# Dense blocks of a four-layer graph kernel: stage 0 split into two stages, one step apart

## Chip, cores and metric

The kernel runs on one core of a Trainium2 chip. The metric is the device time of one execution in microseconds (us); three runs are shown. All data is float32.

## What is computed

Four graph layers are applied in turn to 100,000 node rows of 64 numbers, with 25,000 edges. Each layer adds something to x and takes a LayerNorm:

```python
x = _layernorm(x + _L0_gnn_ref(x, src, dst, edge_attr_32, ...))   # message MLP, segment sum, update MLP
x = _layernorm(x + _L1_gnn_ref(x, src, dst, W, b))                # segment sum of x[src], a product
x = _layernorm(x + _L2_gnn_ref(x, src, dst, gamma, beta))         # statistics over neighbours
x = _layernorm(x + _L3_gnn_ref(x, edge_index, W_edge, ...))       # edge MLP, segment max
```

A row without incoming edges goes through a simpler "dense" form of each layer: layer 0 is `relu(x @ uW1 + ub1) @ uW2 + ub2`, layer 1 only a bias, layers 2 and 3 one product. The kernel computes the dense form for all rows, and overwrites the rows that have edges at the very end.

## The kernel before

Two kinds of work run side by side.

**Dense blocks.** The 100,000 rows are 100 blocks (`BLOCKS`) of 125 x 8 rows. A block goes through four stages, `dense0` to `dense3`, one for each layer. Each engine has its own function of each name. Stage 0 on TensorE (PE): four transposes of `d_rows` into bank 1; the two first products (`w_upd_top`, `w_upd_bot`) into banks 0 and 1; then twelve output products of `d_hid` and `d_rowsT` into bank 0. ScalarE (ACT) copies the transposes to `d_rowsT` ("evacuates" them), takes the ReLU of both banks into `d_hid`, and later the square and the square root of the LayerNorm. VectorE (DVE) adds the bias out of bank 0 (`d_u`, in `from_psum`), and then does the LayerNorm: a reduction (`d_var`), a reciprocal (`d_inv`), a product (`d_x`). Stages 2 and 3 transpose the `d_x` of the stage before, evacuate, multiply by one weight, add a bias and normalise; stage 1 has no work on PE. In step n stage k handles block n-k, so each block moves on one stage a step.

**Edges.** Each layer has 25 steps (`STEPS`) of 1,000 edges, in two chains c=0 and c=1 (`layer0` to `layer3`). GpSimd (POOL) gathers rows by indirect DMA, DVE runs the segment sum as a scan (`e_agg`), and the rows with edges go from layer to layer in tables in DRAM (`edge_rows`). A layer's gathers may not start before the whole table of the layer before is stored.

**Phases.** Phase l (0 to 3) is the 25 edge steps of layer l. Phases 0 and 2 carry one dense step with each edge step, phase 1 two (one with each chain; a "half step" below), phase 3 none. One dense step stands alone before phase 0, between phases 0 and 1, and between 1 and 2. That makes 103 dense steps, n = 0 to 102: 100 blocks and a lag of 3. Most of each phase is a hardware loop; phase 2 has its first step and its last three written out.

**What sets the order.** All waits are on semaphores, and each engine runs its instructions in the order of the program. That order comes from `in_turn`: in a step each stage and each chain is a generator, and the generators listed in `order[phase]` are advanced in rounds, each up to its next `yield`. So what stands in the first piece of every generator is issued first (round 1), then the second pieces, and so on. The same table served all engines:

```python
order = {0: (3, 2, 1, "edges", 0), 1: (3, 2, "edges", 1, 0), 2: ("edges", 3, 2, 1, 0), "alone": (3, 2, 1, 0)}
```

The sync engine (SP) issues the loads and stores by its own program. `store_dense` waits for `d_x[3]` of its block. POOL's phase 3 writes the rows with edges over the dense ones (`results`), so it first waits until all dense stores have landed (`d_store, 32 * BLOCKS`).

## Time and profile before

| | |
|---|---|
| Device time, three runs | 2739.64 us median (2735.62 to 2740.27) |
| Device time of the profiled execution | 2737.12 us |
| Its span, first to last instruction | 2735.4 us |
| Mean granted TensorE clock | 0.867 of full speed |
| Busy | PE 1919.9 us (70%), DVE 1723.7 (63%), POOL 1602.1 (59%), ACT 1059.0 (39%) |
| Phase 0, loop and its like | about 90 to 825 us |
| Phase 1 | about 865 to 1600 us |
| Phase 2 | about 1615 to 2204 us |
| Phase 3 | about 2207 to 2735 us |

A share of the whole span says little here, as each phase has another limit. The phases are read apart, by the start and end times above. A granted clock of 1.00 is TensorE's upper level (2.4 GHz), 0.50 its lower one (1.2 GHz); a mean between them is a mix of both.

### The profile page before, as it was taken

What the parts mean: (1) busy time and instruction counts of PE and PEld (TensorE: products, weight loads), DVE (VectorE), ACT (ScalarE), POOL (GpSimd) and SP (SyncE); (2) the same over time, 40 slices, a digit from 0 to 9 for tenths busy, and PEclk for the clock granted to TensorE, in tenths of its full rate; (3) what the DMA queues carried; (4) which work ended last, traced back from release to release, by engine and by line L of the source; (5) the groups of instructions that cost most, each with busy time, mean ns of one, the idle gap of its engine ahead of it and who ended that gap; (6) DMA issues with size and microseconds to landing.
All of it is one profiled execution on the core that took longest, in us unless ns stands there. A gap on an engine that the chain in (4) does not pass through costs nothing.

```text
span 2735.4 us, 38837 instructions
## 1 busy us (share of the span) xinstructions
PE 1919.9 (70%) x11017; PEld 1468.3 (54%) x11017; DVE 1723.7 (63%) x3383; ACT 1059.0 (39%) x2227; POOL 1602.1 (59%) x1641
## 2 busy tenths in 40 slices
PE   1788888888887777677677666766766756556554
PEld 1566665655665555556556556666666633333332
DVE  4455545545455787787787788888888843333333
ACT  0344444444444444444444444444444311111111
POOL 4777777777776555555555423333333347777776
PEclk9899999999998999999999998888888657777777
DMA  3344333333322333333333333333333322222221
GB/s 98 59 66 67 71 73 69 73 66 70 74 66 70 94 101 94 94 101 95 93 101 97 92 91 97 90 98 101 101 100 93 94 69 72 76 68 77 76 70 51
DMA packets 300280, 226.26 MB, mean 83 GB/s; under 512 B 79958, under 2 KB 258041, under 8 KB 300153
## 3 DMA queue, kind: packets, MB, share of 16 engines
q1 hardware_dynamic: 249036, 187.54, 26.0%
q0 software_dynamic: 51200, 38.27, 7.8%
q8 instruction: 13, 0.21, 0.0%
q14 instruction: 31, 0.25, 0.0%
HBM read 155.73 MB, written 74.66 MB: 84 GB/s over the span
## 4 chain that ended last, share of the span: by engine, by line
POOL 33%; PE 27%; issue 19%; DVE 11%; ACT 7%; SPq 1%; DMA 1%; POOLq 0%; DVEq 0%; ACTq 0%
PE bank L715 15%; POOL e_rows L607 14%; POOL slot_table L611 7%; POOL out_dram L611 7%; POOL e_src L607 5%; PE bank L706 3%; ACT d_hid L856 3%; DVE d_x L1018 3%; PE bank L727 2%; DVE d_u L1027 2%; PE bank L780 2%; PE bank L728 2%; PE bank L805 1%; ACT d_sq L837 1%; DVE e_var L1012 1%
## 5 line engine op out<-in xcount | busy, mean ns | idle before, releaser
L607 POOL DMA_INDIRECT e_src<-edge_rows,source_all x600 | 592.6, 988 | 585.3 <-PE bank L780 326.6
L607 POOL DMA_INDIRECT e_rows<-in_x_dram,index_all x400 | 393.3, 983 | 154.7 <-issue 121.6
L837 ACT ACTIVATE d_sq<-d_u 125x512 f32<-125x512 f32 x400 | 246.7, 628 | 507.3 <-DVE d_u L1027 366.5
L607 POOL DMA_INDIRECT slot_wide<-slot_table,index_all x200 | 200.8, 1004 | 255.1 <-DVE source_all L1173 198.3
L1027 DVE TENSOR_TENSOR d_u<-bank,bias 125x512 f32<-125x512 f32 x300 | 201.4, 684 | 204.6 <-PE bank L715 202.0
L780 PE MATMUL bank<-ident,e_src 125*64 125x125 f32 (+1 forms) x600 | 131.7, 372 | 269.0 <-DMA e_src<-edge_rows,source_all 168.7
L1018 DVE TENSOR_TENSOR d_x<-d_u,d_inv 125x512 f32<-125x512 f32 x400 | 276.6, 692 | 13.7
L1012 DVE TENSOR_REDUCE d_var<-d_sq 125x8 f32<-125x512 f32 x400 | 256.5, 675 | 6.4 <-DMA out_dram<-d_x 4.8
L715 PE MATMUL bank<-w_out_a,d_hid 128*125 128x128 f32 x800 | 162.9, 285 | 119.4 <-ACT d_hid L856 119.4
L1094 DVE TENSOR_TENSOR_SCAN e_agg<-e_mask,e_agg,bank 64x500 f32<-64x500 f32 (+1 forms) x150 | 187.0, 1247 | 90.4 <-PE bank L824 68.1
L780 PEld LDWEIGHTS bank<-ident,e_src 125*64 125x64 f32 (+1 forms) x600 | 86.3, 164 | 293.5 <-issue 287.9
L611 POOL DMA_INDIRECT slot_table<-edge_all,index_all x200 | 207.8, 1039 | 61.0 <-issue 61.0
L611 POOL DMA_INDIRECT out_dram<-e_new,index_all x200 | 197.8, 989 | 69.7 <-issue 60.3
L715 PEld LDWEIGHTS bank<-w_out_a,d_hid 128*125 128x125 f32 x800 | 118.4, 187 | 200.4 <-ACT d_hid L856 200.4
L706 PE MATMUL bank<-ident,d_x 125*128 125x125 f32 x800 | 134.8, 324 | 127.1 <-DVE d_x L1018 127.1
L706 PE MATMUL bank<-ident,e_rows 125*128 125x125 f32 x600 | 108.2, 320 | 142.8 <-DMA e_rows<-in_x_dram,index_all 123.7
L1073 DVE TENSOR_TENSOR e_u<-bank,bias 125x512 f32<-125x512 f32 (+1 forms) x100 | 55.8, 558 | 221.8 <-PE bank L715 221.8
L849 ACT ACTIVATE d_rowsT<-bank 128x500 f32<-128x500 f32 x300 | 166.0, 579 | 60.8 <-PE bank L706 55.3
L706 PEld LDWEIGHTS bank<-ident,d_x 125*128 125x128 f32 x800 | 112.5, 170 | 136.7 <-DVE d_x L1018 74.1
L837 ACT ACTIVATE e_sq<-e_u 125x512 f32<-125x512 f32 (+1 forms) x200 | 114.9, 575 | 183.0 <-DVE e_u L1073 151.4
L840 ACT ACTIVATE d_std<-d_var,col_eps 125x8 f32<-125x8 f32 x400 | 111.3, 298 | 175.1 <-DVE d_var L1012 175.0
L706 PEld LDWEIGHTS bank<-ident,e_rows 125*128 125x128 f32 x600 | 83.6, 169 | 152.3 <-DMA e_rows<-in_x_dram,index_all 130.6
(191 smaller groups left out, 4526.8 us busy)
## 6 DMA issues: line engine op xcount, KB each, us to landing
e_mask<-same_row SPq DMA_DIRECT2D x150, 250.0 KB
edge_rows<-e_new SPq DMA_DIRECT2D x150, 224.0 KB
e_rows<-edge_rows SPq DMA_DIRECT2D x150, 224.0 KB
d_rows<-in_x_dram SPq DMA_DIRECT2D x100, 224.0 KB
out_dram<-d_x SPq DMA_DIRECT2D x100, 224.0 KB
e_mask<-forget_row SPq DMA_DIRECT2D x50, 250.0 KB
e_src<-edge_rows,source_all POOLq DMA_INDIRECT x600
e_rows<-in_x_dram,index_all POOLq DMA_INDIRECT x400
```

The source lines that it names most:

```text
L607: pool.indirect_dma_start(out=o, out_offset=None, in_=table, in_offset=bass.IndirectOffsetOnAxis(ap=idx_col, axis=0)).then_inc(s, 16)
L611: pool.indirect_dma_start(out=table, out_offset=bass.IndirectOffsetOnAxis(ap=idx_col, axis=0), in_=i, in_offset=None, bounds_check=N - 1, ...
L706: last = pe.transpose(o[:, q * P:(q + 1) * P], rows(q), ident[0:P, 0:P])
L715: last = pe.matmul(o[0:P, q * width:(q + 1) * width], a[:, q * P:(q + 1) * P], w, start=k == 0, stop=k == len(terms) - 1)
L780: last = pe.transpose(b1[0:width, q * P:(q + 1) * P], e_src[c][:, q, 0:width], ident[0:P, 0:P])
L837: act.activation(o_sq, u, ACT.Square).then_inc(squared, 1)
L840: act.activation(o_std, var, ACT.Sqrt, bias=col_eps[0:P, :], scale=1.0 / D).then_inc(stded, 1)
L849: act.activation(d_rowsT[l][:, :], b[:, 0:CE], ACT.Copy).then_inc(d_ev[l], 1)
L1012: dve.tensor_reduce(o_var, i_sq, AX.X, ALU.add).then_inc(summed, 1)
L1018: dve.tensor_tensor(o_new, u, o_inv.unsqueeze(2).to_broadcast([P, width, D]), ALU.mult).then_inc(normed, 1)
L1027: dve.tensor_tensor(d_u[l][:, :, :], b[0:P, :].rearrange("p (r d) -> p r d", d=D), bias[l][0:P, :, :], ALU.add).then_inc(d_us[l], 1)
L1094: dve.tensor_tensor_scan(o[0:rows, :], e_mask[c][0:rows, :], i, before[0:rows, CE - 1:CE], op0, op1).then_inc(scanned[c], 1)
```

## The change

Stage 0 becomes two stages. `dense0` keeps the transposes, the evacuation, the first products and the ReLU. A new `dense0_out` has the output products, the bias and the LayerNorm, and handles the block one step later. There are now five stages, so stage numbers in the tables shift by one (4, 3, 2 are what was 3, 2, 1; 1 is `dense0_out`), and the lag is four steps. `dense0_out` is first among the dense stages in `order`; ACT gets a table of its own, `act_order`, in which it stands after the evacuations of 4 and 3. The number of dense steps stays at 103, and the last stage of the last block falls into the first step of phase 3 (the entry 3 of the tables). SP stores each block one step later, and the last one after it has issued the first loads of phase 3.

```diff
-        order = {0: (3, 2, 1, "edges", 0), 1: (3, 2, "edges", 1, 0), 2: ("edges", 3, 2, 1, 0), "alone": (3, 2, 1, 0)}
-
-        def phases(eng, dense, layers, resolve=None):
+        order = {0: (1, 4, 3, 2, "edges", 0), 1: (1, 4, 3, "edges", 2, 0), 2: ("edges", 1, 4, 3, 2, 0),
+                 3: ("edges", 4), "alone": (1, 4, 3, 2, 0)}
+
+
+        act_order = {0: (4, 3, 1, 2, "edges", 0), 1: (4, 3, 1, "edges", 2, 0), 2: ("edges", 4, 3, 1, 2, 0),
+                     3: ("edges", 4), "alone": (4, 3, 1, 2, 0)}
+
+        def phases(eng, order, dense, layers, resolve=None):
...
                     if l < 3:
                         dense_step(l, base[l] + t, edges)
+                    elif isinstance(t, int):
+                        dense_step(3, base[2] + STEPS + t, edges)
                     else:
                         in_turn(*edges)
...
-                if not isinstance(n, int) or n >= 4:
-                    store_dense(n - 4)
+                if not isinstance(n, int) or n >= 5:
+                    store_dense(n - 5)
...
-            store_dense(BLOCKS - 1)
+            store_dense(BLOCKS - 2)
             store_last(2)
             all_stored(2)
             for c in range(2):
                 load(3, 0, c)
+            store_dense(BLOCKS - 1)
...
                 pe.matmul(b1[:, 0:CE], w_upd_bot[:, :], d_rowsT[0][:, :], start=True, stop=True).then_inc(d_hm, 1)
-                yield
+
+            def dense0_out(n):
                 pe.wait_ge(d_relu, n + 1)
-                products(b0, D2, ((d_hid[0], w_out_a[:, :]), (d_hid[1], w_out_b[:, :]), (d_rowsT[0], center2[:, :])), d_mm[0])
+                products(d_bank[0], D2, ((d_hid[0], w_out_a[:, :]), (d_hid[1], w_out_b[:, :]), (d_rowsT[0], center2[:, :])), d_mm[0])
+                yield
...
                 last.then_inc(d_relu, 1)
-                yield
+
+            def dense0_out(n):
                 yield from dense_norm(0, n)
...
             def dense0(n):
                 yield
-                yield
+
+            def dense0_out(n):
                 from_psum(d_bank[0], 0, n)
                 yield
                 again(dve, d_us[1], 1, n)
```

**DVE in a half step of phase 1.** Names are those of the program; the semaphore numbers tell the stage (`dense_product0`: the output products of stage 0; `dense_std3`: the square root of stage 3, the last one in both kernels; `scanned`, `tr_1`: chain 1 of the edges). Before, from the `d_x` of stage 1 to the next half step's scan:

```order
L1018 TENSOR_TENSOR d_x<-d_u,d_inv 125x512 [waits dense_inverse1]
L1027 TENSOR_TENSOR d_u<-bank,bias 125x512 [waits dense_normed0,dense_product0]
L1015 RECIPROCAL d_inv<-d_std 125x8 [waits dense_std3]
L1018 TENSOR_TENSOR d_x<-d_u,d_inv 125x512 [waits dense_inverse3]
L1015 RECIPROCAL d_inv<-d_std 125x8 [waits dense_std2]
L1018 TENSOR_TENSOR d_x<-d_u,d_inv 125x512 [waits dense_inverse2]
L1018 TENSOR_TENSOR e_new<-e_u,e_inv 125x512 [waits inv_0]
L1012 TENSOR_REDUCE d_var<-d_sq 125x8 [waits dense_squared0,dense_biased1]
L1018 TENSOR_TENSOR d_x<-d_u,d_inv 125x512 [waits dense_inverse0]
L1094 SCALAR_TENSOR_TENSOR e_agg<-e_mask,e_agg,bank 64x500 [waits scanned_0,flag_1,tr_1]
```

Now, the same place:

```order
L1029 TENSOR_TENSOR d_x<-d_u,d_inv 125x512 [waits dense_inverse1]
L1026 RECIPROCAL d_inv<-d_std 125x8 [waits dense_std3]
L1029 TENSOR_TENSOR d_x<-d_u,d_inv 125x512 [waits dense_inverse3]
L1026 RECIPROCAL d_inv<-d_std 125x8 [waits dense_std2]
L1029 TENSOR_TENSOR d_x<-d_u,d_inv 125x512 [waits dense_inverse2]
L1029 TENSOR_TENSOR e_new<-e_u,e_inv 125x512 [waits inv_0]
L1038 TENSOR_TENSOR d_u<-bank,bias 125x512 [waits dense_normed0,dense_product0]
L1106 SCALAR_TENSOR_TENSOR e_agg<-e_mask,e_agg,bank 64x500 [waits scanned_0,flag_1,tr_1]
L1053 TENSOR_TENSOR d_u<-d_x,bias 125x512 [waits dense_normed1,dense_normed0]
L1023 TENSOR_REDUCE d_var<-d_sq 125x8 [waits dense_squared0,dense_biased1]
```

The `d_u` that waits for the output products stood ahead of the last normalisations of the half step, and now stands behind them, ahead of the scan.

**PE in a step of phase 2.** `e_src`, `e_agg`, `e_rows`, `e_srcT` belong to the edges, the rest to the dense blocks. Before:

```order
L780 MATMUL bank<-ident,e_src 128x125 x8
L706 MATMUL bank<-ident,d_rows 128x125 x4
L805 MATMUL bank<-ones,e_agg 125x2 x8
L715 MATMUL bank<-w_l,d_rowsT 125x128 x4
L728 MATMUL bank<-d_rowsT,w_upd_bot 128x500
L715 MATMUL bank<-w_out_a,d_hid 125x128
...
L706 MATMUL bank<-ident,e_rows 128x125 x8
L715 MATMUL bank<-w_gamma,e_srcT 125x128 x8
```

Now:

```order
L790 MATMUL bank<-ident,e_src 128x125 x8
L723 MATMUL bank<-w_out_a,d_hid 125x128
...
L714 MATMUL bank<-ident,d_rows 128x125 x4
L815 MATMUL bank<-ones,e_agg 125x2 x8
L723 MATMUL bank<-w_l,d_rowsT 125x128 x4
L736 MATMUL bank<-d_rowsT,w_upd_bot 128x500
L714 MATMUL bank<-ident,e_rows 128x125 x8
L723 MATMUL bank<-w_gamma,e_srcT 125x128 x8
```

The twelve output products (the row with `w_out_a` and the lines left out behind it) moved from behind the first products to right behind the transposes of `e_src`, ahead of the small sums over `e_agg`.

**PE in the first step of phase 3**, which had no dense work before. Now:

```order
L790 MATMUL bank<-ident,e_src 64x125 x4
L714 MATMUL bank<-ident,d_x 128x125 x4
L833 MATMUL bank<-e_srcT,w_xj 64x500
...
L834 MATMUL bank<-e_rowsT,w_xi 64x500
L723 MATMUL bank<-w_l,d_rowsT 125x128 x4
L723 MATMUL bank<-w_l,e_rowsT 125x64
```

The rows with `d_x` and `w_l,d_rowsT` are the last block's last stage.

## Rows read from the trace of the kernel before

**Rows 1.** Busy time by stretch, one for each phase; the last four columns: clock, DMA share, GB/s.

```profile
90.00:820.00 730.00, 615.27 (x3348) 439.70 (x3346) 372.21 (x645) 323.85 (x620) 559.66 (x560) 0.92 0.36 69
865.00:1600.00 735.00, 514.79 (x3392) 424.73 (x3392) 575.59 (x1094) 334.78 (x749) 387.72 (x384) 0.94 0.36 95
1655.00:2150.00 495.00, 346.31 (x2144) 308.95 (x2144) 428.36 (x953) 223.99 (x496) 164.42 (x168) 0.83 0.37 97
2240.00:2735.00 495.00, 281.86 (x1313) 172.22 (x1312) 179.93 (x331) 92.54 (x189) 368.65 (x379) 0.74 0.27 70
```

**Rows 2.** Waits in phase 0 (90 to 820 us): us in total, times, longest.

```profile
PE bank L706 <- DMA e_rows<-in_x_dram,index_all: 114.6, 23, 8.2
POOL e_rows L607 <- issue: 114.3, 375, 0.3
```

**Rows 3.** Waits in phase 1 (865 to 1600 us).

```profile
POOL slot_wide L607 <- DVE source_all L1173: 185.7, 22, 8.8
PE bank L706 <- DVE d_x L1018: 122.2, 49, 2.5
DVE d_u L1027 <- PE bank L715: 115.2, 63, 2.4
```

**Rows 4.** The chain that ended last, through two half steps of phase 1: start, us, what.

```profile
1206.76 1.93 PE bank L706 x8
1214.65 1.25 ACT d_hid L856 x2
1215.95 2.90 PE bank L715 x24
1218.87 0.69 DVE d_u L1027
1219.71 0.69 DVE d_x L1018
1220.55 0.69 DVE d_x L1018
1236.11 1.07 PE bank L706 x8
```

**Rows 5.** Timeline of PE and of DVE at the end of that half step.

```profile
1221.37 1.07 PE L706 MATMUL bank<-ident,d_x 125*128 125x125 f32 x8 [2.54 <-DVE d_x L1018]
1224.47 1.25 DVE L1094 TENSOR_TENSOR_SCAN e_agg<-e_mask,e_agg,bank 64x500 f32<-64x500 f32 x1
```

**Rows 6.** Waits of DVE and of PE in phase 2 (1700 to 2100 us).

```profile
DVE d_u L1027 <- PE bank L715: 18.6, 24, 1.4
DVE e_agg L1094 <- PE bank L780: 9.0, 17, 0.7
PE bank L780 <- ACT e_src L904: 65.8, 17, 3.9
```

**Rows 7.** DVE timeline: the scans of two steps of phase 2, 20 steps apart.

```profile
1662.68 2.64 DVE L1094 TENSOR_TENSOR_SCAN e_agg<-e_mask,e_agg,bank 128x500 f32<-128x500 f32 x2 [0.74 <-PE bank L780]
2140.55 2.64 DVE L1094 TENSOR_TENSOR_SCAN e_agg<-e_mask,e_agg,bank 128x500 f32<-128x500 f32 x2 [0.17 <-PE bank L780]
```

**Rows 8.** Two stretches of phase 2, as in rows 1.

```profile
1835.00:1855.00 20.00, 11.96 (x94) 10.25 (x93) 18.04 (x45) 9.75 (x23) 5.57 (x7) 1.00 0.33 82
1856.00:1864.00 8.00, 8.00 (x39) 8.00 (x39) 6.60 (x18) 2.94 (x6) 5.96 (x7) 0.50 0.48 122
```

**Rows 9.** PE timeline: the same sixteen matmuls in two steps of phase 2.

```profile
1848.20 2.01 PE L715 MATMUL bank<-w_gamma,e_srcT 128*125 128x128 f32 x16 [1.14 <-ACT e_srcT L914]
2176.73 3.78 PE L715 MATMUL bank<-w_gamma,e_srcT 128*125 128x128 f32 x16 [0.86 <-ACT e_srcT L914]
```

**Rows 10.** Timeline of SP and POOL where phase 2 ends and phase 3 begins.

```profile
2203.57 0.51 SPq L354 DMA_DIRECT2D edge_rows<-e_new  x1
2206.95 0.94 POOL L607 DMA_INDIRECT e_src<-edge_rows,source_all  x1 [34.55 <-DMA edge_rows<-e_new]
2232.65 1.01 POOL L611 DMA_INDIRECT out_dram<-e_new,index_all  x1 [4.30 <-DVE e_new L1018]
```

More of the change, by code:

```diff
@@ L460, in step @@
                             store(l, t - 1, c)
-                        store_dense(n + c - 4)
+                        store_dense(n + c - 5)
                 if l == 1:
@@ L480, in _ @@
             load_dense(0)
-            for t in range(3):
+            for t in range(4):
                 step(0, t)
-            with sp.Fori(3, STEPS) as t:
+            with sp.Fori(4, STEPS) as t:
                 step(0, t)
@@ L486, in _ @@
             store_last(0)
-            store_dense(base[1] - 5)
+            store_dense(base[1] - 6)
             all_stored(0)
@@ L493, in _ @@
             store_last(1)
-            store_dense(base[2] - 5)
+            store_dense(base[2] - 6)
             load_dense(base[2])
@@ L728, in dense0 @@
                 pe.matmul(b1[:, 0:CE], w_upd_bot[:, :], d_rowsT[0][:, :], start=True, stop=True).then_inc(d_hm, 1)
+            def dense0_out(n):
+                pe.wait_ge(d_relu, n + 1)
+                products(d_bank[0], D2, ((d_hid[0], w_out_a[:, :]), (d_hid[1], w_out_b[:, :]), (d_rowsT[0], center2[:, :])), d_mm[0])
                 yield
-                pe.wait_ge(d_relu, n + 1)
-                products(b0, D2, ((d_hid[0], w_out_a[:, :]), (d_hid[1], w_out_b[:, :]), (d_rowsT[0], center2[:, :])), d_mm[0])
             def dense1(n):
@@ L827, in layer3 @@
                 products(b0, D, ((e_rowsT[c], w_l3[:, 0:D]), (e_hid[c], center2[:, 0:D])), prod[c])
-            phases(pe, (dense0, dense1, dense2, dense3), (layer0, layer1, layer2, layer3))
+            phases(pe, order, (dense0, dense0_out, dense1, dense2, dense3), (layer0, layer1, layer2, layer3))
         @block.scalar
@@ L924, in layer3 @@
                 yield from tail(3, t, c, CT)
-            phases(act, (dense0, dense1, dense2, dense3), (layer0, layer1, layer2, layer3))
+            phases(act, act_order, (dense0, dense0_out, dense1, dense2, dense3), (layer0, layer1, layer2, layer3))
         @block.vector
@@ L1173, in resolve @@
                 dve.tensor_tensor(source_row[:, at], slot_all[:, at], slot_fill[:, :], ALU.add).then_inc(src_known, 1)
-            phases(dve, (dense0, dense1, dense2, dense3), (layer0, layer1, layer2, layer3), resolve)
+            phases(dve, order, (dense0, dense0_out, dense1, dense2, dense3), (layer0, layer1, layer2, layer3), resolve)
 _INS = ['x', 'src', 'dst', 'edge_attr_32', 'L0_gnn_mW1', 'L0_gnn_mb1', 'L0_gnn_mW2', 'L0_gnn_mb2', 'L0_gnn_uW1',
```

## The prediction

> **What bounds the kernel now.** I read the busy times by stretch first, since the four phases have different limits [rows 1]. Then the waits inside phases 0 and 1, then the chain and the timelines of single steps.
>
> Phase 0 belongs to POOL: its gathers and scatters follow each other with only issue time between them (375 times 0.3 us), while PE waits for gathered rows, 114.6 us in 23 waits, about 5 us a step [rows 2]. POOL is busy 559.7 of 730 us, and the issue gaps are most of the rest [rows 1]. Phase 3 is POOL's too, 368.7 of 495 us at the same cadence [rows 1]. Neither can get shorter by moving dense work, as long as POOL is not made to wait.
>
> Phase 1 is not bound by any one engine's load. A half step takes (1236.11 - 1206.76) / 2 = 14.68 us [rows 4]. In it DVE is busy 575.6 / (735 / 14.68) = 11.5 us and PE 514.8 / 50.1 = 10.3 us [rows 1]. What sets the pace is a ring. PE's first products end, ACT takes the ReLU (1.25 us), PE makes the output products (2.90), DVE adds the bias out of bank 0 (0.69), and only then comes to the two products `d_x` of stages 3 and 2 (0.84 us apart) for which PE's next transposes wait [rows 4]. PE idles 2.54 us before these transposes [rows 5], in 49 half steps 122.2 us in all; DVE waits for PE's products up to 2.4 us a time [rows 3].
>
> Phase 2 is close to DVE's load. Twenty steps take 2140.55 - 1662.68 = 477.9 us, 23.9 each [rows 7]; DVE is busy 428.4 of 495 us [rows 1]. It waits for PE's products and for the transposes ahead of the scan 18.6 + 9.0 us in 400 us, 16.7 steps: 1.65 us a step [rows 6]. PE stands still for up to 3.9 us at the end of each step, until ACT has squared the next sources [rows 6], and the granted clock falls from 1.00 to 0.50 around the start of the next one [rows 8].
>
> **Phase 1, part by part.** PE's own order does not change here: the output products were the last piece of a half step and become the first of the next, right behind the same first products. They still wait for the same ReLU. What changes is DVE. The `d_u` of stage 0 stood ahead of the last two `d_x`, and now stands behind them and `e_new`. So while PE waits for the ReLU and makes its output products (1.25 + 2.90 us), DVE finishes the half step instead of waiting, and the transposes can start right behind the output products.
>
> Two ways to the new period. From the chain: 14.68 less the idle time of 2.54 gives 12.1. From the load: DVE's 11.5, plus about 0.2 because PE's eight transposes (1.07 us) and four more come between the last `d_x` and the scan while DVE has only `e_new` and `d_u` to do, plus about 0.3 for waits inside the chain of slot numbers (`resolve`) and at the loop's end, gives 12.0. I take 12.2. In both, DVE becomes the bound and PE has little idle time left, so its clock should hold at the 0.94 of today or above. The bounds: 11.7 (DVE's load nearly bare) and 13.4 (half of what is gained comes back). Over 48 half steps, leaving out the first and the last, which hang on the phase's ends: 48 x (14.68 - 12.2) = **-119 us**, from -143 to -61.
>
> POOL stays hidden: it waits 8.4 us in each step (185.7 / 22) for the slot numbers [rows 3]. A step of two half steps loses 5 us, so 3.4 us of cover is left. If it were gone, POOL's 29.35 - 8.4 = 20.9 us would set a step, 10.5 us a half step, below DVE's.
>
> **Phase 2.** Here PE's order does change. The output products leave the place behind the ReLU, and stand between the edge transposes and all else in the new step. DVE's `d_u` of stage 0 stands right behind the two scans. The waits of before for it vanish (they are part of the 1.65 us). The new one: when the first four edge transposes are done, the scans start and take 2.6 us [rows 7]. PE has four more transposes (half of the eight that take 1.07 or, at the slow clock, 1.93 us [rows 4]) and the 24 pieces of the output products. At the full clock that is 0.5 + 2.9 = 3.4 us, and DVE waits 0.8. At the lower clock sixteen like matmuls take 3.78 us against 2.01 [rows 9], so 24 take 5.7; 0.95 + 5.7 = 6.6 us, and DVE waits 4.0. Behind that `d_u` on DVE stand the statistics and everything else of the step, so the wait counts in full. The lower clock holds at least through part of the step's start [rows 8]. I take the middle, 2.4, and 0.5 us for the scan's own wait, as it is now. Period: 23.9 - 1.65 + 2.4 + 0.5 = 25.1 us, +1.2. Over the 22 steps that still have a full set of stages: **+26 us**, from -9 (0.8) to +62 (4.0).
>
> The page "TensorE: Matmul & The Clock Gate" of the Trainium skill, section "HAM oscillation — how this bites in real kernels", speaks against this place: bursts separated by idle time begin throttled, each one anew. By that rule the output products, now the first dense burst behind the idle time, would all run at the slow level, and the sum would have +62 in place of +26. The trace agrees so far as the clock is 0.50 for 8 us after a step's start and 1.00 in the rest [rows 8].
>
> **Ends of phases.** The lag of four instead of three puts one more dense stage into each of the last three steps of phase 2. On DVE a stage is a bias, a reduction and a `d_x`, about 2.1 us by the durations of phase 1, and part of it falls into waits: +5 us together (0 to 7). In exchange the start is lighter, which POOL hides.
>
> In phase 3 the last dense store is now late. Today POOL starts `results` at 2232.65 as soon as `e_new` is there [rows 10]. In the new order the block's last `d_x` comes just ahead of that `e_new`, itself some 1.5 us later through the added work (most of a stage's 2.1 us on DVE), and then SP has to issue two transfers (about 0.9 us) and they have to land. From the last store of phase 2 (2203.57 + 0.51) to the gather that waits for it (2206.95) took 2.9 us [rows 10]. Together about 5 us on the chain that POOL runs from there to the end, with nothing to hide it: **+5** (2 to 9). SP's loads for the second step stand behind that store; they have POOL's eight scatters as cover, each 1.0 us and an issue gap of 0.3.
>
> **Sum:** -119 + 26 + 5 + 5 = -83 us. Against the profiled execution, 2737.1 - 83 = 2654; the median of the three runs lies 2.5 above it, so 2656.
>
> **Rivals.**
> - *The clock is up in time.* The dense burst brings the clock back early in phase 2 and DVE waits near 0.8 us. For it: PE is then denser. Against: its idle time in front is no shorter. 2656 - 35 = 2621. Chance 0.14.
> - *All output products of phase 2 at the lower clock*, wait 4.0 us. For it: 0.50 over 8 us [rows 8]. 2656 + 36 = 2692. The page cited above gives this one. Chance 0.13.
> - *Phase 1 gains half.* A chain through ACT (square of stage 1, evacuation, ReLU, all in one queue) closes just above DVE's load, and a half step takes 13.4 us. 2656 + 58 = 2714. Chance 0.14.
> - *The wait only moves (slower).* In phase 1 `d_u` now heads DVE's half step, and scan, `d_u` of stage 1, evacuation and first products stand behind it. If the output products end later than the transposes let the scan start, PE's idle time goes from ahead of the transposes to ahead of the first products. At full price 2.5 us come back in each half step, phase 1 keeps its 14.68, and the +36 of the rest stand alone: 2776. It decides once 1.7 of the 2.5 us come back (83 / 48). Against it: behind the output products PE needs 1.07 us and four transposes before the scan anyway, and `d_u` takes 0.69, so it should fit. Chance 0.06.
>
> **The numbers.** My forecast has 0.52, a change that cancels out 0.01, and a range of its own of 2635 to 2675. The range to give reaches from the first rival's lower side to between the second and the third: 2605 to 2705. What this kernel's runs can tell from no change is about 0.2%, 5.5 us. Faster by more than that: 0.92; within it: 0.02; slower: 0.06.
>
> **What would show it.** Right: in phase 1 the half step is near 12.2 us, DVE is busy over 90% of it, and PE's wait for `d_x` ahead of the transposes falls from 2.5 us to a few tenths. In phase 2 a step is near 25 us, with a DVE wait for the output products right behind the scans, and the output products at different speeds. POOL's first scatter of `results` comes some 5 us later against the last gather ahead of it. Wrong: a half step over 13 us with PE idle ahead of `w_upd_top`; a step of phase 2 under 23.9; or POOL waiting for anything new in phase 0 or 1.

## The result, and the profile after

The changed kernel takes 2670.24 us (median of 3 runs, 2667.81 to 2671.87) against 2739.64 before: a ratio of 0.9749, with a 95% interval of 0.9733 to 0.9765. The forecast was 2656 with a range of 2605 to 2705. The profiled execution has a span of 2666.1 us against 2735.4, so 69.3 us less. I split it at four transfers of POOL which stand in both programs: the first gather of slot numbers, the first gather of sources in phases 2 and 3, and the first scatter of results. POOL's timeline after (start, us, what, and in brackets its idle time before and what ended it):

```profile
840.66 1.20 POOL L615 DMA_INDIRECT slot_wide<-slot_table,index_all  x1 [3.39 <-DMA slot_table<-edge_all,index_all]
1476.99 0.94 POOL L615 DMA_INDIRECT e_src<-edge_rows,source_all  x1 [32.26 <-DMA edge_rows<-e_new]
2134.98 0.94 POOL L615 DMA_INDIRECT e_src<-edge_rows,source_all  x1 [34.14 <-DMA edge_rows<-e_new]
2163.86 1.01 POOL L619 DMA_INDIRECT out_dram<-e_new,index_all  x1 [7.48 <-DMA out_dram<-d_x]
```

The first two of before (the others are in [rows 10]):

```profile
830.21 0.99 POOL L607 DMA_INDIRECT slot_wide<-slot_table,index_all  x1 [2.86 <-DMA slot_table<-edge_all,index_all]
1605.08 0.94 POOL L607 DMA_INDIRECT e_src<-edge_rows,source_all  x1 [39.43 <-DMA edge_rows<-e_new]
```

| stretch | before | after | difference | predicted |
|---|---|---|---|---|
| phase 0 (start to the slot numbers) | 830.2 | 840.7 | +10.5 | 0 |
| phase 1 | 774.9 | 636.3 | -138.5 | -119 |
| phase 2 | 601.9 | 658.0 | +56.1 | +26 +5 |
| to the first scatter of results | 25.7 | 28.9 | +3.2 | +5 |
| rest of phase 3 | 502.8 | 502.2 | -0.5 | 0 |

How exact such a stretch is can be read off the experiments below, several of which have the same program in a phase. Eight kernels with the changed kernel's phase 0 reach the slot numbers between 838.7 and 843.6 us, three with that of the kernel before between 830.2 and 833.3. Nine with the changed kernel's phase 1 take 630.9 to 639.0 us for it.

So phase 1 gave 20 us more than forecast, phase 2 took 25 more, and phase 0 took 10 that were not in the sum at all. The busy time by stretch after, against [rows 1] (PE, PEld, DVE, ACT, POOL, then clock, DMA share, GB/s):

```profile
90.00:820.00 730.00, 611.71 (x3249) 425.05 (x3249) 366.76 (x631) 314.01 (x612) 562.15 (x552) 0.93 0.34 68
870.00:1450.00 580.00, 454.55 (x3289) 375.24 (x3287) 553.04 (x1061) 329.96 (x721) 377.35 (x387) 0.99 0.43 118
1560.00:2060.00 500.00, 339.68 (x1990) 302.22 (x1989) 393.97 (x876) 195.05 (x457) 147.82 (x152) 0.74 0.34 88
```

Phase 1: DVE is busy 553 of 580 us, 95%, against 78% before, and the clock is 0.99 in place of 0.94. Phase 2: the clock went down from 0.83 to 0.74 and DVE's share from 87% to 79%. In phase 1 PE's timeline shows two half steps:

```profile
1201.10 1.07 PE L714 MATMUL bank<-ident,d_x 125*128 125x125 f32 x8 [0.74 <-DVE d_x L1029]
1212.82 1.07 PE L714 MATMUL bank<-ident,d_x 125*128 125x125 f32 x8 [0.82 <-DVE d_x L1029]
1224.77 1.07 PE L714 MATMUL bank<-ident,d_x 125*128 125x125 f32 x8 [0.74 <-DVE d_x L1029]
```

A half step is (1224.77 - 1201.10) / 2 = 11.83 us against 14.68 [rows 4], and PE's wait ahead of these transposes fell from 2.54 [rows 5] to 0.74 us. In phase 2 the same place of a step reads, on PE:

```profile
1633.89 0.65 PE L714 MATMUL bank<-ident,e_rows 125*128 125x125 f32 x4 [3.16 <-DVE e_rows L1160]
1637.60 3.77 PE L723 MATMUL bank<-w_gamma,e_srcT 128*125 128x128 f32 x16 [2.27 <-ACT e_srcT L925]
1644.67 1.90 PE L790 MATMUL bank<-ident,e_src 125*128 125x125 f32 x8 [3.30 <-ACT e_src L915]
```

and by windows of 2 us, where the clock goes:

```profile
1632.00:1634.00 2.00, 0.11 (x1) 0.11 (x2) 1.90 (x7) 2.00 (x6) 0.00 (x0) 1.00 0.00 0
1636.00:1638.00 2.00, 0.40 (x2) 0.41 (x3) 1.93 (x6) 1.55 (x4) 0.00 (x0) 0.50 0.53 170
1646.00:1648.00 2.00, 2.00 (x11) 2.00 (x10) 1.87 (x2) 0.00 (x0) 1.69 (x2) 0.50 0.80 203
1650.00:1652.00 2.00, 2.00 (x22) 2.00 (x20) 1.19 (x2) 0.85 (x2) 1.64 (x2) 1.00 0.48 120
```

PE has three idle pieces a step, 3.16, 2.27 and 3.30 us. Before, `w_gamma` took 2.01 us in 22 of the 25 steps (in the last three 3.8, as in the second row of [rows 9]). Now it stands behind two idle pieces, the clock has gone to 0.50 (1.2 GHz), and it takes 3.4 to 3.8 us in all 25. In the step shown the clock stays at 0.50 until the second half of the next step's output products. Before, the output products stood between two idle pieces, the one ahead of them here and the 1.14 us ahead of `w_gamma` [rows 9]:

```profile
1843.32 0.48 PE L715 MATMUL bank<-w_out_a,d_hid 128*125 128x128 f32 x2 [3.02 <-ACT d_hid L856]
```

DVE's waits in phase 2 (1560 to 2040 us; total, times, longest):

```profile
DVE d_u L1038 <- PE bank L723: 37.2, 18, 2.7
DVE e_u L1082 <- PE bank L723: 27.5, 38, 1.0
DVE e_agg L1106 <- PE bank L790: 14.0, 19, 0.7
```

Per step: 2.07 us for the output products, 1.5 for `e_u` (which reads `w_gamma`'s sums), 0.74 ahead of the scans. The twelve pairs of output products take 3.4 to 5.0 us together, by the step, where before they took 2.9. A step is 26.17 us ((2038.49 - 1567.50) / 18, from scan to scan) against 23.9 [rows 7].

### The profile page after: what moved, and what is told of

It is laid out like the page before. It is cut to its first block, busy times and chain, and to the rows that moved or that the text cites. A ratio compares the mean times of both kernels' runs of the same rounds, so it can differ in the third digit from the quotient of the medians.

```text
span 2666.1 us, 38897 instructions
## 1 busy us (share of the span) xinstructions
PE 1898.2 (71%) x11017; PEld 1440.8 (54%) x11017; DVE 1719.8 (65%) x3383; ACT 1048.4 (39%) x2227; POOL 1594.8 (60%) x1641
## 4 chain that ended last, share of the span: by engine, by line
POOL 35%; DVE 25%; issue 22%; PE 11%; ACT 4%; DVEq 1%; DMA 1%; SPq 1%; POOLq 0%; ACTq 0%
POOL e_rows L615 15%; POOL slot_table L619 8%; PE bank L723 8%; POOL out_dram L619 7%; DVE d_var L1023 5%; POOL e_src L615 5%; DVE d_x L1029 4%; DVE d_u L1038 4%; DVE d_u L1053 2%; DVE e_var L1023 2%; PE bank L790 2%; ACT d_sq L847 1%; DVE e_u L1078 1%; DVE d_inv L1026 1%; ACT d_rowsT L859 1%
## 5 line engine op out<-in xcount | busy, mean ns | idle before, releaser
L615 POOL DMA_INDIRECT e_src<-edge_rows,source_all x600 | 585.4, 976 | 628.8 <-PE bank L790 385.8
L615 POOL DMA_INDIRECT slot_wide<-slot_table,index_all x200 | 191.2, 956 | 145.8 <-DVE source_all L1185 88.5
L1023 DVE TENSOR_REDUCE d_var<-d_sq 125x8 f32<-125x512 f32 x400 | 262.5, 677 | 2.3 <-ACT d_sq L847 0.6
L714 PE MATMUL bank<-ident,e_rows 125*128 125x125 f32 x600 | 122.7, 349 | 187.0 <-DMA e_rows<-in_x_dram,index_all 83.1
L723 PE MATMUL bank<-w_out_a,d_hid 128*125 128x128 f32 x800 | 173.9, 302 | 78.7 <-ACT d_hid L866 78.7
L714 PEld LDWEIGHTS bank<-ident,e_rows 125*128 125x128 f32 x600 | 91.0, 183 | 217.0 <-DVE e_rows L1160 103.5
L723 PEld LDWEIGHTS bank<-w_out_a,d_hid 128*125 128x125 f32 x800 | 135.4, 212 | 121.5 <-ACT d_hid L866 121.5
L892 ACT ACTIVATE e_rowsT<-bank 128x500 f32<-128x500 f32 x100 | 57.3, 582 | 283.7 <-PE bank L790 202.8
L723 PE MATMUL bank<-w_out_b,d_hid 128*125 128x128 f32 x800 | 165.9, 292 | 0.0
L723 PE MATMUL bank<-center,d_rowsT 128*125 128x128 f32 x800 | 165.0, 291 | 0.0
```

What stands on the lines that cost most here:

```text
L615: pool.indirect_dma_start(out=o, out_offset=None, in_=table, in_offset=bass.IndirectOffsetOnAxis(ap=idx_col, axis=0)).then_inc(s, 16)
L714: last = pe.transpose(o[:, q * P:(q + 1) * P], rows(q), ident[0:P, 0:P])
L723: last = pe.matmul(o[0:P, q * width:(q + 1) * width], a[:, q * P:(q + 1) * P], w, start=k == 0, stop=k == len(terms) - 1)
L892: act.activation(e_rowsT[c][:, :], e_bank[c][0][:, 0:CE], ACT.Copy).then_inc(rowsT[c], 1)
L1023: dve.tensor_reduce(o_var, i_sq, AX.X, ALU.add).then_inc(summed, 1)
```

## The experiments

There are twelve more kernels. Each ratio is against runs of the kernel before that were made beside it (medians from 2738.31 to 2741.75 us). Times of POOL's four transfers are used throughout to say where a difference lies. "Phase 2" of a run is the stretch of the table above: 601.9 us before, 658.0 after.

### Phase 1: what gave the 138 us

**Two kernels: DVE late without the new step, and more work on DVE.** The first is the kernel before, with one more `yield` on VectorE and ScalarE:

```diff
@@ dense0 on VectorE, and likewise ahead of dense_norm(0, n) on ScalarE
                 yield
                 yield
+                if at_phase[0] == 1:
+                    yield
                 from_psum(d_bank[0], 0, n)
```

> The kernel before, in which only the bias addition and the LayerNorm of its first dense stage, in phase 1, stand one round later on VectorE and ScalarE. TensorE's order and the step between the stages are as they were. The half step was 14.68 us, with two idle pieces of VectorE: 2.4 us before that stage's d_u, and the piece before the transposes' way back. Theory A (most of the gain of phase 1 is that VectorE no longer stands waiting for the output products, whoever's lag it is): this alone gives most of it, half step 12 to 13 us, -85 to -135 us over 50 half steps: 2605 to 2655 us. Theory B (the step between the stages is what pays, because d_x of this stage feeds the next stage's transposes and must be ready a round earlier than TensorE asks for it): TensorE's bank 0 waits for the late d_x, and the time stays within 30 us of the kernel before, 2710 to 2770 us, or above it.

Measured: 2653.84 us, ratio 0.9692 (0.9676 to 0.9708), so this small edit is faster than the whole change (0.9749). Phase 1 takes 689.5 us: -85.3 of the -138.5 come without the step between the stages. The rest is in DVE's waits (865 to 1450 us), which the changed kernel has not:

```profile
DVE d_var L1017 <- ACT d_sq L840: 33.7, 44, 0.8
DVE d_inv L1020 <- ACT d_std L843: 16.5, 45, 0.4
```

That is 1.1 us a half step: DVE adds the bias as the last thing, and must then wait for ACT's square and square root of that same tile, since its `d_x` is wanted in the next round. The step between the stages puts the scan and other stages between these links. Theory A came out, at the slow end of its range: DVE's order alone gives 62% of the gain in phase 1. Theory B did not: its 2710 us or more was far off, and the rest of the gain lies in DVE's waits for ScalarE, not in TensorE's wait for bank 0. That the step between the stages gives this rest is read from these waits (1.1 us in some 48 half steps is 53 us).

The second is the changed kernel with one instruction more:

```diff
@@ dense1 on VectorE
+                if at_phase[0] == 1:
+                    dve.tensor_tensor(spare[1][0][:, :, :], d_x[0][:, :, :], bias[1][0:P, :, :], ALU.add)
                 dve.tensor_tensor(d_u[1][:, :, :], d_x[0][:, :, :], bias[1][0:P, :, :], ALU.add).then_inc(d_us[1], 1)
```

> The changed kernel, which in phase 1 makes one more addition of d_x and a bias on VectorE for each half step, into a spare tile (0.6 us; the output stays the same). Theory A: VectorE, busy 94% of phase 1, sets its half step of 11.83 us, and the time is paid whole: +0.6 x 51 = about +30 us, 2695 to 2705 us. Theory B: what sets the half step is a chain through TensorE, ScalarE and VectorE with slack between, and VectorE's idle 6% (0.7 us a half step) takes it up: +0 to +10 us, 2670 to 2680 us.

Measured: 2697.31 us, ratio 0.9853 (0.9837 to 0.9869). Phase 1 is 662.8 us, +26.5, or 0.53 of each 0.6 us added. VectorE is the bound of phase 1 now, as the prediction had it.

**ScalarE's own order.** The change gave ScalarE a table of its own, which the prediction did not cost.

```diff
-            phases(act, act_order, (dense0, dense0_out, dense1, dense2, dense3), (layer0, layer1, layer2, layer3))
+            phases(act, order, (dense0, dense0_out, dense1, dense2, dense3), (layer0, layer1, layer2, layer3))
```

> The changed kernel, in which ScalarE takes the stages in the same order as TensorE and VectorE in place of the order of its own that the change gave it. The square of the output products' stage (0.6 us, and it waits for VectorE's d_u) then stands ahead of the evacuations of stages 4, 3 in each phase, not behind them. Theory A: in phase 1 VectorE is busy 94% of the time and the evacuations have no slack: they come 0.6 to 0.8 us later, the products behind them too, VectorE waits, and the half step goes from 11.83 to 12.2 to 12.6 us, +20 to +40 us in phase 1; 2685 to 2715 in all. Theory B: VectorE has the scan and d_u between (1.9 us), which cover the delay: within 5 us of 2670, and the order of its own is worth nothing here.

Measured: 2695.60 us, ratio 0.9840 (0.9827 to 0.9854), about 25 above the changed kernel. By the transfers: +7.8 in phase 0, +20.0 in phase 1 (656.4), 0 in phase 2. Its phase 0 ends at 848.4 us, 4.8 beyond the latest of the eight above, so most of it is real. DVE's wait in phase 1 that the changed kernel hardly has (0.2 us, once):

```profile
DVE e_u L1078 <- PE bank L723: 10.3, 45, 0.4
```

0.23 us a half step is about half of the 0.4 lost; where the other half lies I did not find. Theory A, at its lower edge. ScalarE's timelines show the mechanism:

```profile
1219.61 0.68 DVE L1038 TENSOR_TENSOR d_u<-bank,bias 125x512 f32<-125x512 f32 x1
1220.33 0.63 ACT L847 ACTIVATE d_sq<-d_u 125x512 f32<-125x512 f32 x1 [3.65 <-DVE d_u L1038]
1220.86 1.05 ACT L859 ACTIVATE d_rowsT<-bank 128x500 f32<-128x500 f32 x2
```

With one order ACT sits idle for 3.65 us until `d_u` is there, and the evacuations come behind its square. In the changed kernel they come first, 2.98 us of idle time and no square ahead of them.

### Phase 2: what took the 56 us

**Moving the two new stages one round.**

```diff
-        order = {... 2: ("edges", 1, 4, 3, 2, 0),
+        order = {... 2: ("edges", 4, 3, 1, 2, 0),
...
+        late = {2: (0, 1)}
+        def later(chain):
+            yield
+            yield from chain
...
-                        chains.append(dense[k](n - k))
+                        chain = dense[k](n - k)
+                        chains.append(later(chain) if k in late.get(phase, ()) else chain)
```

> The changed kernel, with its two new stages taken one round later within phase 2 alone (both stages on every engine; output products then stand between the transposes of d_rows and the first products of TensorE's last group, so that work stands again where TensorE now waits 3.2 us a step for VectorE's e_rows). Theory A: the missing work between the first products and the transposes of e_rows costs the step the wait and, through the clock that falls to half there, the longer w_gamma group and VectorE's new wait for it. Then the granted clock over phase 2 goes back from 0.74 to 0.8 or more, w_gamma's sixteen take 2.0 us instead of 3.8, VectorE's wait before e_u falls from 1.5 to under 0.5 us a step, and its wait before stage 0's d_u (2.1 us a step) goes too, since the sums are ready long before: a step of 26.2 us falls by 2.5 to 4 us, to 22.2 to 23.7, over some 24 steps -60 to -95 us, 2575 to 2610 us in all. Theory B: VectorE is the bound of the step and its waits move elsewhere, since the other stages' chains are as long as before: step 25 to 26 us, 2640 to 2670 us. Phases 0, 1 and 3 stay as they are by both.

Measured: 2664.63 us, ratio 0.9723 (0.9707 to 0.9740); phase 2 is 657.5 us, a step 25.8 us in the mean. Theory A's -60 to -95 us failed, but not all of the theory. `w_gamma` did come back, to 2.01 to 2.86 us in 22 of the 25 steps, in place of 3.4 to 3.8:

```profile
1667.10 2.58 PE L730 MATMUL bank<-w_gamma,e_srcT 128*125 128x128 f32 x16 [2.22 <-ACT e_srcT L932]
```

The mean clock over the phase stayed at 0.74, since it is now low elsewhere in the step, from the transposes of `e_src` into the output products. DVE's wait changed its owner:

```profile
DVE d_u L1045 <- PE bank L730: 49.1, 28, 3.2
DVE e_agg L1113 <- PE bank L797: 12.5, 19, 0.8
DVE e_u L1089 <- PE bank L730: 10.2, 19, 1.0
```

The wait ahead of `e_u` fell from 1.5 to 0.55 us a step, about as theory A had it, and that ahead of the bias additions rose from 2.07 to 2.6: the output products stand later on PE, about half of them still at the low clock, and DVE had been moved with them. So work put back ahead of `e_rows` does bring `w_gamma` back to the high clock, and this placement gains nothing by it, because the products for which DVE waits come late again.

**Spare products on PE.** Three kernels give PE work that no one needs, the output unchanged. The first makes the first products twice, one behind the other; the other two repeat stage 3's products into their own bank once VectorE has read it:

```diff
@@ dense0 on TensorE (the first of the three)
+                for _ in range(1 if at_phase[0] == 2 else 0):
+                    pe.matmul(b0[:, 0:CE], w_upd_top[:, :], d_rowsT[0][:, :], start=True, stop=True)
+                    pe.matmul(b1[:, 0:CE], w_upd_bot[:, :], d_rowsT[0][:, :], start=True, stop=True)
@@ dense_linear on TensorE (the second: (2, 2), the third: (2, 2, 3))
                 products(d_bank[l], D2, ((d_rowsT[l], w[:, :]),), d_mm[l])
+                if l == 3 and at_phase[0] == 2:
+                    for spares in (2, 2, 3):
+                        yield
+                        pe.wait_ge(d_us[3], n + 1)
+                        for _ in range(spares):
+                            for q in range(CT):
+                                pe.matmul(d_bank[3][0:P, q * D2:(q + 1) * D2], d_rowsT[3][:, q * P:(q + 1) * P], w[:, :],
+                                          start=True, stop=True)
```

> The changed kernel, which in phase 2 makes stage 0's first products twice, one behind the other, into the same banks (the output stays the same). It adds about 1.7 us of TensorE work a step just ahead of the place where TensorE idles 3.2 us and its granted clock falls to 0.5. Theory A (the clock): the idle piece shrinks to 1.5 us, the clock stays up, w_gamma's sixteen take 2.0 us instead of 3.8 and VectorE's wait before e_u (1.5 us a step) goes to 0.5; although there is more work, the step gets shorter by 0.7 to 1.5 us, -15 to -35 us in all (2635 to 2655). Theory B (the place alone): the clock doesn't follow, and the added products delay the ReLU and stage 1 by up to 1.7 us a step or are hidden: 2670 to 2710 us.

Measured: 2669.26 us, ratio 0.9752 (0.9736 to 0.9768), phase 2 658.4 us: nothing either way, just under theory B's range. The first idle piece shrank, the second did not, and the clock fell ahead of `w_gamma` all the same (its mean over 1560 to 2060 us went from 0.74 to 0.78):

```profile
1632.93 1.44 PE L717 MATMUL bank<-ident,e_rows 125*128 125x125 f32 x8 [1.48 <-DVE e_rows L1166]
1636.63 3.77 PE L726 MATMUL bank<-w_gamma,e_srcT 128*125 128x128 f32 x16 [2.26 <-ACT e_srcT L931]
```

So the first link of theory A failed: shrinking this one piece does not keep the clock up. What a high clock at `w_gamma` would give was left untested. The run is a control as well: 1.7 us more of products a step, with `w_gamma` still slow, change nothing. The second fills both pieces:

> The changed kernel, in which TensorE makes stage 3's products four times more in each step of phase 2, into their own bank after VectorE has read it: twice in the 3.2 us in which it waits for e_rows, twice in the 2.3 us in which it waits for e_srcT (about 1 us each at full clock; the output stays the same). Theory A (the clock): the middle of the step has hardly any idle piece of TensorE left, the granted clock stays at 1.00 there, w_gamma's sixteen take 2.0 us instead of 3.8, VectorE's wait before e_u falls from 1.5 to 0.5 us or less, and the step of 26.2 us gets 1.0 to 1.5 us shorter: -20 to -35 us in all, 2635 to 2650, though TensorE has 4 us more to do. Theory B (the clock's fall doesn't hang on these idle pieces, or e_u's wait doesn't hang on the clock): w_gamma stays at 3.8 us, the added work pushes it back by up to 2 us, and the time is 2670 to 2710 us.

Measured: 2617.25 us, ratio 0.9554 (0.9536 to 0.9572). With 4 us more for PE to do in a step, phase 2 takes 607.2 us, 50.8 less, and a step 23.91. The same two places:

```profile
1623.34 0.65 PE L717 MATMUL bank<-ident,e_rows 125*128 125x125 f32 x4 [0.41 <-DVE e_rows L1171]
1627.05 2.01 PE L726 MATMUL bank<-w_gamma,e_srcT 128*125 128x128 f32 x16 [0.51 <-ACT e_srcT L936]
1632.39 1.88 PE L801 MATMUL bank<-ident,e_src 125*128 125x125 f32 x8 [3.34 <-ACT e_src L926]
```

`w_gamma` takes 2.01 us, and DVE's wait ahead of `e_u` is gone from the list. The gain is larger than the 20 to 35 us of theory A, because the wait for the output products fell too, from 2.07 to 1.5 us a step. The third idle piece, 3.34 us, is left, and the transposes behind it still take 1.88 us. What is left of DVE's waits:

```profile
DVE d_u L1049 <- PE bank L726: 29.9, 20, 1.8
DVE e_agg L1117 <- PE bank L801: 13.4, 19, 0.8
```

The third kernel fills that piece too:

> The changed kernel with the spare products of the earlier run (twice two repetitions of stage 3's products in the middle of each step of phase 2; 2617 us, a step of 23.9) and three more repetitions behind w_gamma, some 3 us of TensorE work in the 3.3 us in which it waits for the squared sources at the end of a step (the output stays the same). Theory A (the clock at a step's start hangs on the idle piece ahead of it): the edge transposes take 1.02 us in place of 1.88 and all output products run at the full clock; VectorE's wait for them falls from 1.5 to about 0.5 us, the one before the scans from 0.7 to 0.4: -1 to -1.4 us a step, -20 to -35 us, 2582 to 2600 in all. Theory B (the clock is not the cause there, or the pieces that remain are enough to make it fall): 2610 to 2625.

Measured: 2582.75 us, ratio 0.9420 (0.9405 to 0.9436), the fastest of all: 3.4% below the changed kernel (0.9420 / 0.9749). Phase 2 takes 572.2 us, a step 22.37, and the windows and waits (1560 to 1960 us) read:

```profile
1600.00:1750.00 150.00, 133.33 (x1079) 119.36 (x1077) 137.03 (x308) 69.16 (x163) 54.98 (x56) 1.00 0.40 102
```

```profile
DVE d_u L1049 <- PE bank L726: 6.2, 18, 0.3
DVE e_agg L1117 <- PE bank L801: 5.2, 18, 0.3
1603.13 1.08 PE L801 MATMUL bank<-ident,e_src 125*128 125x125 f32 x8 [0.72 <-ACT e_src L926]
```

The clock is 1.00 until 2010 us and falls only in the last two of the 25 steps. Up to there all output products take 0.38 us a pair, and DVE is busy 91% (137.03 of 150 us). The mechanism of theory A held in both, here with the time at the near edge of its range, and theory B fell. Together the low clock was worth 85.8 us of phase 2 in the changed kernel, more than the 56.1 by which the change had made it longer. How much of it the kernel before would gain from such work was not tried.

**DVE late in phase 2.** First in the kernel before (its condition above becomes `in (1, 2)`):

> The kernel before, with VectorE's and ScalarE's part of the output products' LayerNorm one round later, in phase 1 (as in the run before, 2653.8 us) and now in phase 2 too, where VectorE waited 1.1 us a step for these products. Theory A: in phase 2 the scaling of e_rows then runs in that wait, TensorE's transposes of e_rows start earlier, and a step falls from 23.9 us by 0.5 to 1.1: -10 to -25 us against 2653.8, so 2629 to 2644. Theory B: the reduction and d_x of that stage now close the step, with its square and root waited for (1.1 us, as phase 1 of the run before shows): no gain, 2650 to 2665.

Measured: 2643.22 us, ratio 0.9651 (0.9634 to 0.9668), 10.6 less than with phase 1 alone; phase 2 is 591.7 us, 10.2 below the kernel before. Theory A at its lower edge. Then in the changed kernel, alone and with the spare products of the third kernel above:

```diff
-                        chains.append(dense[k](n - k))
+                        chain = dense[k](n - k)
+                        chains.append(later(chain) if (phase, k) == delayed else chain)
@@ on ScalarE and on VectorE: delayed = (2, 1)
```

> The changed kernel, in which only the output products' bias addition and LayerNorm stand one round later on VectorE and ScalarE in phase 2 (behind the statistics of the edges); TensorE's order is as in the changed kernel and there are no spare products. Theory A: VectorE's wait of 2.1 us a step for the output products goes, its other work moves ahead by as much, and the first products, which need bank 0 back, come about when they come now: step 26.2 to 24.0 to 24.8 us, 2635 to 2655 us in all. Theory B: what is gained comes back as a longer wait for e_u, since TensorE's first products and all behind them now wait for the late d_u and run at the low clock: 2660 to 2680.

Measured: 2662.82 us, ratio 0.9717 (0.9699 to 0.9735), phase 2 647.9 us: -10.1. The time lies in theory B's range, but not by its mechanism: the wait for `e_u` did not grow, it is 0.8 us a step where it was 1.5. The wait has moved to the statistics, which read PE's small sums over `e_agg` behind the output products:

```profile
DVE e_stat L1147 <- PE bank L820: 37.3, 16, 2.9
DVE e_u L1087 <- PE bank L728: 12.6, 16, 1.0
```

> Both edits of the two runs beside it together: spare products in all three idle pieces of TensorE in phase 2, and VectorE's and ScalarE's part of the output products one round later. If the clock and the place are two separate parts of the loss, the step comes near VectorE's work of 21.7 us and its short waits, 22.0 to 22.8 us: 2555 to 2580 in all. If one already takes what the other would, it is the better of the two runs beside it, within 10 us.

Measured: 2594.82 us, ratio 0.9458 (0.9439 to 0.9477), 12 us above the spare products alone, phase 2 580.9 us. Neither expectation holds to the letter: it misses 2555 to 2580, and the better of the two runs by 12 us where 10 were allowed. The two parts do not add up: with the clock up, DVE waits 0.3 us for the output products, and delaying its part makes PE wait 1.8 us a step for bank 0:

```profile
PE bank L743 <- DVE d_u L1054: 29.9, 17, 1.8
```

### Phase 0: where 10 us come from

POOL's transfers follow each other with 0.3 us of issue time in both kernels, but they are longer. Groups of POOL in 90 to 820 us, before and after (total, mean ns, idle before):

```profile
L607 POOL DMA_INDIRECT e_rows<-in_x_dram,index_all x375 | 368.5, 983 | 114.3 <-issue 114.3
L611 POOL DMA_INDIRECT slot_table<-edge_all,index_all x185 | 192.6, 1041 | 56.4 <-issue 56.4
```

```profile
L615 POOL DMA_INDIRECT e_rows<-in_x_dram,index_all x368 | 366.0, 995 | 112.1 <-issue 112.1
L619 POOL DMA_INDIRECT slot_table<-edge_all,index_all x184 | 197.0, 1070 | 56.0 <-issue 56.0
```

The long ones begin beside instructions of DVE that read two operands from SBUF, so two kernels add work of DVE in phase 0, of the one kind and of the other, and leave the output as it is:

```diff
@@ the first: in norm, twice for each dense normalisation
+                if spares is not None and at_phase[0] == 0:
+                    for o in spares:
+                        dve.tensor_tensor(o[:, :, :], u, o_inv.unsqueeze(2).to_broadcast([P, width, D]), ALU.mult)
@@ the second: in from_psum
+                if at_phase[0] == 0:
+                    for o in (spare[l][0:2] if l == 3 else spare[l]):
+                        dve.tensor_tensor(o[:, :, :], b[0:P, :].rearrange("p (r d) -> p r d", d=D),
+                                          bias[l][0:P, :, :], ALU.add)
```

> The changed kernel, which in phase 0 makes two more products d_u x d_inv per dense normalisation on VectorE, into spare tiles: 8 more instructions of 0.69 us a step that read two operands from SBUF (the output stays the same). VectorE is busy half of phase 0, so it has the time; TensorE and ScalarE do nothing more. Theory A (POOL's indirect transfers get longer while VectorE runs an instruction with two operands from SBUF; the change added 10 us to phase 0 by moving such instructions onto transfers): POOL's mean transfer goes up from 0.99 and 1.06 us, and the first gather of slot numbers comes 20 to 60 us later than 840.7. Theory B (POOL's transfers don't depend on VectorE, the 10 us have another cause): transfers as they are, that marker within 5 us of 840.7.

> The changed kernel, which in phase 0 makes 8 more bias additions a step on VectorE into spare tiles (stages 0, 2 and 3), each as long as those of the run beside it (0.69 us), but with one operand from PSUM in place of two from SBUF (the output stays the same). If what lengthens POOL's transfers is the second operand from SBUF, then the marker (first gather of slot numbers, 840.7) moves by less than a third of what the run beside it shows, and the mean transfers stay near 0.99 and 1.06 us. If it is VectorE's activity as such, or the later evacuation of banks, it moves by as much as there.

Measured: 2666.73 us (ratio 0.9740, 0.9720 to 0.9759) with more SBUF reads, and 2675.27 (0.9764, 0.9746 to 0.9782) with more PSUM reads. The first gather of slot numbers comes at 845.03 and 854.14 us, +4.4 and +13.5. The 4.4 is within theory B's 5 us, and only 1.4 us beyond the latest of the eight kernels with one phase 0 (838.7 to 843.6), so it is hardly a difference. The 13.5 is one. Theory A, with its 20 to 60 us for more SBUF reads, failed, and the second kernel, which should have moved the marker by less than a third of the first, moved it by more. POOL's groups in the two runs:

```profile
L619 POOL DMA_INDIRECT e_rows<-in_x_dram,index_all x368 | 373.5, 1015 | 112.2 <-issue 112.2
L623 POOL DMA_INDIRECT slot_table<-edge_all,index_all x181 | 190.8, 1054 | 55.1 <-issue 55.1
```

```profile
L619 POOL DMA_INDIRECT e_rows<-in_x_dram,index_all x362 | 365.2, 1009 | 110.3 <-issue 110.3
L623 POOL DMA_INDIRECT slot_table<-edge_all,index_all x181 | 200.4, 1107 | 55.2 <-issue 55.2
```

Phase 0 has 400 transfers of the one kind and 200 of the other. With these means they take 601, 612, 617 and 625 us in the kernel before, the changed one and these two: +11, +15 and +24 against markers of +10.5, +14.8 and +23.9. So the lengths of the transfers make up the whole difference. What makes one long is seen in single transfers, here of the changed kernel, POOL and then DVE:

```profile
226.21 0.94 POOL L615 DMA_INDIRECT e_rows<-in_x_dram,index_all  x1 [0.30 <-issue]
227.46 1.48 POOL L619 DMA_INDIRECT slot_table<-edge_all,index_all  x1 [0.30 <-issue]
```

```profile
227.36 0.69 DVE L1029 TENSOR_TENSOR e_new<-e_u,e_inv 125x512 f32<-125x512 f32 x1
227.97 0.68 DVE L1038 TENSOR_TENSOR d_u<-bank,bias 125x512 f32<-125x512 f32 x1
```

The transfer that starts 0.10 us behind the start of `e_new` is 0.54 us longer than its neighbour, about what was left of that instruction. I sorted all transfers of POOL that begin in 90 to 820 us in the four traces by what DVE had started 0.03 to 0.45 us before (the rest, which began at other moments of an instruction or behind small ones, are left out of the table):

| DVE's instruction | transfers | mean us | longest |
|---|---|---|---|
| product or sum, two operands in SBUF | 276 | 1.29 | 1.52 |
| scan, two operands in SBUF | 25 | 1.36 | 1.96 |
| bias addition, one operand in PSUM | 172 | 0.96 | 1.02 |
| reduction | 203 | 0.96 | 1.02 |
| none running | 922 | 0.97 | 1.02 |

Behind the first kind the length falls with the time since the start of the instruction: 1.39 us in the mean at 0.1 to 0.2 us, 1.27 at 0.2 to 0.3, 1.18 at 0.3 to 0.4, 1.10 at 0.4 to 0.5, and 0.97 or less from 0.5 on. What is added is a little less than what is left of the instruction's 0.69 us. So it is not how much DVE does, but whether a transfer begins just behind the start of such an instruction. The kernel with more PSUM reads has as many of these hits as the one with more SBUF reads (83 and 88, against 55 in the changed kernel), though no instruction with two operands in SBUF was added to it: the added instructions shift when the others begin. Against 0.96 us each, the transfers take 23.5, 33.0, 37.2 and 44.2 us more in the four kernels, in the order above. This is read from the four traces; no run set one start against the other by itself.

The Trainium skill, "SBUF — State Buffer", section "Who interferes with whom", states that a VectorE instruction with two SBUF inputs contends with a GpSimd instruction that reads SBUF. The lengths above agree, if POOL's indirect transfers count as such, which no run here shows by itself. The same section of the Trainium skill tells of a probe in which `tensor_tensor` did not stall DMA, and gives a reason that it marks as inferred. Here 0.54 us were added to an indirect transfer of POOL, so for this kind of transfer the measurement decides.

## Why the prediction was right, point by point

- **Phase 1, -119 us: right in mechanism, 20 us too small.** The output products' `d_u` no longer holds up the two `d_x`, PE's wait went from 2.54 to 0.74 us, and DVE bounds the phase (the added 0.6 us was paid with 0.53). The half step came to 11.83, near the lower bound of 11.7, where I took 12.2, above both of my own sums (12.1 and 12.0): 48 x 0.37 = 18 us of the 20. DVE's busy time in a half step came to 553.04 / (580 / 11.83) = 11.3 us and not 11.5; the 0.5 us on top of it was there. What the prediction did not say is that there are two gains: 85 us by DVE's order, and 53 by the square and root that the step between the stages covers. POOL stayed hidden as forecast: it waits 75.7 / 22 = 3.4 us in each step for the slot numbers (870 to 1450 us), just the cover that was said to be left.
- **The ring ahead of the transposes** did not close elsewhere; the rival of 13.4 us a half step and the one by which the wait only moves did not come. PE's wait for the ReLU went from 1.34 us (66.8 us in 50 waits) to 1.52 (73.0 in 48), beside DVE's work.
- **Phase 2, +26 us: the mis-sized term.** The wait for the output products was predicted at 2.4 us a step (0.8 to 4.0) and measured at 2.07, that ahead of the scans at 0.5 and measured at 0.74. Missing was a third, for `e_u`: 1.5 us a step, where it had been 0.36 (6.0 us in 16.7 steps). I asked only what the output products do where they now stand, and not what their old place loses. There they had been the work between two idle pieces of PE (3.02 us ahead of them, 1.14 ahead of `w_gamma`), and kept the clock up for `w_gamma` (2.01 us; now 3.77). 26.17 instead of 25.1 us, over 22 steps, is 24 us of the 25 by which phase 2 was off. Two kinds of run show that it is the clock: with both new stages one round later `w_gamma` is back at 2.0 to 2.9 us and the wait for `e_u` at 0.55, and with spare products in all three idle pieces it takes 2.01 and the step 22.4.
- **The rival with all output products at the lower clock** (5.7 us) did not come: they took 3.4 to 5.0 us. Of the twelve pairs in the step at 1646 us seven took 0.63 us and four 0.38, and one lay between (0.46). The rule on bursts behind idle time, for which the prediction cited the Trainium skill, "TensorE: Matmul & The Clock Gate", was half right for the output products, and it hit `w_gamma`, to which I had not applied it.
- **Ends of phases, +5 and +5:** of phase 2's 56.1 us, 22 steps of 2.27 us leave 6.2 for its ends, near the first 5. The second was +3.2, measured at the start of phase 3, by the late dense store that was foreseen (7.48 us of wait, of which 4.30 were there before [rows 10]).
- **Phase 0, 0 us: wrong by 10.5.** The prediction said only that phase 0 can't get shorter, and its sum took the time as fixed. The number of POOL's transfers was; their length was not.
- **ScalarE's own order** had no term. Without it the gain would be about 25 us smaller.

The errors, -20, +25 and +10, partly cancel: the forecast was 14 us too low. That it came so near is in part luck.

## What to carry to other kernels

When work moves, cost the place it leaves as well as the place it goes to: on TensorE, work between two idle pieces can be what keeps the clock up for the matmuls behind it, and in this kernel 7 us of products that no one reads made a step 3.8 us shorter. Before splitting a stage over two steps, try the cheap part alone: one more round of delay on VectorE and ScalarE gave 85 of 138 us here, and with no loss in phase 2 a better time than the whole change.

## What the runs showed of the hardware

- The granted clock of TensorE went to 0.50 in a step with idle pieces of 1.48, 2.26 and 3.30 us between the work, and to 0.50 (1633 to 1635 us of the second kernel with spare products) behind one of 3.34, with none above 0.74 before it in the step. With the longest at 0.74 it stayed at 1.00.
- An indirect transfer of POOL took 0.94 to 1.02 us with VectorE at rest or behind an instruction of it that reads PSUM, up to 1.52 when it began just behind the start of a product or sum of VectorE with two operands from SBUF (0.69 us long), and up to 1.96 behind such a scan (1.25 us).
